# Statistics and roots of the last group of batches, moved across a stage boundary

## What was changed

The statistics (`bn_stats`, `bn_aggr`) of the last group, its slot roots and its row roots are taken out of the stage of the dense experts. They are computed in the slot stage instead: on VectorE at the end of period -1 (`late_statistics`), behind the first group's slots and ahead of its diagonal, and on GpSimd at the end of period -1 (`late_roots`), behind the low halves of unit 0. The tile `rsq` with the sums of squares is kept across the barrier. The counts of the stage's semaphores are moved up by the ten operations, and the last group's first slots wait for them.

```diff
--- before.py
+++ after.py
@@ -1018,7 +1018,7 @@
     pw = ctx.enter_context(nc.psum_tensor("pw", [P, DC * D], F32))
     rows = sb("rows", [KP, 2, KT, D])
     sqr = sb("sqr", [KP, D])
-    rsq, rms = sb("rsq", [KP, GB * KT]), sb("rms", [KP, GB * KT])
+    rsq, rms = t["rsq"], sb("rms", [KP, GB * KT])
     half_k = sb("half_k", [KP, 1])
     folded = sem("folded")
     su, qk = sem("su2"), sem("qk")
@@ -1149,6 +1149,8 @@
                     x = x_all[:, g * GB + i, :]
                     dve.scalar_tensor_tensor(out=x, in0=py[:S, e % 2, i, :], scalar=gates_all[:, g * GB + i, e:e + 1],
                                              in1=x, op0=ALU.mult, op1=ALU.add).then_inc(added.sem, 1)
+            if isinstance(g, int) and g == NG - 1:
+                return
             for i in range(GB):
                 dve.wait_ge(*added(g, (E0 - 1) * GB + i + 1))
                 dve.sem_inc(apart.sem, 1)
@@ -1239,8 +1241,6 @@
             pool.wait_ge(w_hi.sem, 2 * n + 2)
             pool.tensor_tensor(w2s[1][:, es, :], w2[:, es, :], w2s[0][:, es, :].bitcast(F32), ALU.subtract).then_inc(w_lo.sem, 1)
         groups(pool, body)
-        row_roots(NG - 1)
-        slot_roots(NG - 1)
 
 
 
@@ -1293,6 +1293,7 @@
 
     ones = sb("ones3", [P, P])
     mhalf = sb("mhalf3", [P, 1])
+    rsq, row_ms = t["rsq"], sb("row_ms", [KP, GB * KT])
     cx = [t["cx0"], sb("cx1", [KP, GB, KT, D + 1])]
     cT = [t["cT0"], sb("cT1", [P, GB, DC, KEYS])]
     hT = [sb(f"hT{g}", [P, DC, GN]) for g in range(HB)]
@@ -1356,6 +1357,7 @@
     def is_last(n):
         return is_unit(n) and round_of(n) == ROUNDS - 1
 
+    LATE = 10
     PERIODS = range(-3, UNITS + 3)
     PQ_ORDER = (("ss", 0, 0), ("rb", 0, 0), ("q", 0, 0), ("q", 1, 0), ("sl", 0, 1),
                 ("sl", 1, 1), ("fin", 0, -1), ("fin", 1, -1))
@@ -1660,6 +1662,8 @@
             if 2 * g + j:
                 before = ("sl", 0, n) if j else ("sl", 1, [m for m in range(n) if is_first(m)][-1])
                 dve.wait_ge(*pq_done(*before))
+            if g == NG - 1 and j == 0:
+                dve.wait_ge(rt_up, LATE)
             for q in range(2):
                 b = g * GB + 2 * j + q
                 m = dve.tensor_scalar(sl[:, q, :], x_all[:, b, :], mean[:, b:b + 1], roots[:, 0, b:b + 1], ALU.subtract, ALU.mult)
@@ -1809,6 +1813,13 @@
             dve.scalar_tensor_tensor(out=hT[group(n) % HB][:, c, :], in0=tz[:, c, :], scalar=0.5, in1=nn[:, c, :],
                                      op0=ALU.mult, op1=ALU.add).then_inc(h_up, 1)
 
+        def late_statistics():
+            for i in range(GB):
+                dve.bn_stats(st[:, i, :], x_all[:, (NG - 1) * GB + i, :]).then_inc(fs_up, 1)
+            for i in range(GB):
+                dve.wait_ge(fs_up, i + 1)
+                dve.bn_aggr(mv[:, 1, i, :], st[:, i, :]).then_inc(fm_up, 1)
+
         def finish(n, j):
             if not is_last(n):
                 return
@@ -1820,10 +1831,10 @@
             dve.wait_ge(fa_up, 2 * g + j + 1)
             for q in range(2):
                 dve.bn_stats(st[:, 2 * j + q, :], x_all[:, g * GB + 2 * j + q, :]).then_inc(fs_up, 1)
-            if g >= 2 and j == 0:
-                dve.wait_ge(rt_up, 7 * (g - 1))
+            if g and j == 0:
+                dve.wait_ge(rt_up, LATE + 7 * (g - 1))
             for q in range(2):
-                dve.wait_ge(fs_up, GB * g + 2 * j + q + 1)
+                dve.wait_ge(fs_up, GB * (g + 1) + 2 * j + q + 1)
                 dve.bn_aggr(mv[:, g % 2, 2 * j + q, :], st[:, 2 * j + q, :]).then_inc(fm_up, 1)
 
         for n in PERIODS:
@@ -1885,6 +1896,8 @@
             update_hi(n, 2)
             update_hi(n, 3)
             update_lo(n, 2)
+            if n == -1:
+                late_statistics()
 
     @block.gpsimd
     def _(pool):
@@ -1931,22 +1944,45 @@
             g = group(n)
             at = slice(g * GB, (g + 1) * GB)
             half, var = mhalf[:S, 0:1].to_broadcast([S, GB]), mv[:, g % 2, :, 1]
-            pool.wait_ge(fm_up, GB * (g + 1))
+            pool.wait_ge(fm_up, GB * (g + 2))
             pool.tensor_scalar(tmp[:, 0, :], var, LN_EPS, None, ALU.add).then_inc(rt_up, 1)
-            pool.wait_ge(rt_up, 7 * g + 1)
+            pool.wait_ge(rt_up, LATE + 7 * g + 1)
             pool.tensor_tensor(roots[:, 0, at], tmp[:, 0, :], half, ALU.pow).then_inc(rt_up, 1)
-            pool.wait_ge(rt_up, 7 * g + 2)
+            pool.wait_ge(rt_up, LATE + 7 * g + 2)
             pool.tensor_tensor(tmp[:, 1, :], var, roots[:, 0, at], ALU.mult).then_inc(rt_up, 1)
-            pool.wait_ge(rt_up, 7 * g + 3)
+            pool.wait_ge(rt_up, LATE + 7 * g + 3)
             pool.tensor_tensor(tmp[:, 2, :], tmp[:, 1, :], roots[:, 0, at], ALU.mult).then_inc(rt_up, 1)
-            pool.wait_ge(rt_up, 7 * g + 4)
+            pool.wait_ge(rt_up, LATE + 7 * g + 4)
             pool.tensor_scalar(tmp[:, 3, :], tmp[:, 2, :], RMS_EPS, None, ALU.add).then_inc(rt_up, 1)
-            pool.wait_ge(rt_up, 7 * g + 5)
+            pool.wait_ge(rt_up, LATE + 7 * g + 5)
             pool.tensor_tensor(roots[:, 1, at], tmp[:, 3, :], half, ALU.pow).then_inc(rt_up, 1)
             pool.tensor_copy(mean[:, at], mv[:, g % 2, :, 0]).then_inc(rt_up, 1)
 
         pool.memset(blank[:, 0:2 * D], 0.0).then_inc(blanked, 1)
         pool.memset(blank[:, 2 * D:], 1.0).then_inc(blanked, 1)
+        def late_roots():
+
+            at, rows = slice((NG - 1) * GB, NG * GB), slice((NG - 1) * GB * KT, NG * GB * KT)
+            half, var = mhalf[:S, 0:1].to_broadcast([S, GB]), mv[:, 1, :, 1]
+            pool.tensor_scalar(row_ms[:], rsq[:], 1.0 / D, RMS_EPS, ALU.mult, ALU.add).then_inc(rt_up, 1)
+            pool.wait_ge(rt_up, 1)
+            pool.tensor_tensor(row_root[:, rows], row_ms[:], mhalf[:KP, 0:1].to_broadcast([KP, GB * KT]), ALU.pow).then_inc(rt_up, 1)
+            pool.wait_ge(rt_up, 2)
+            pool.tensor_tensor(row_rms[:, rows], row_ms[:], row_root[:, rows], ALU.mult).then_inc(rt_up, 1)
+            pool.wait_ge(fm_up, GB)
+            pool.tensor_scalar(tmp[:, 0, :], var, LN_EPS, None, ALU.add).then_inc(rt_up, 1)
+            pool.wait_ge(rt_up, 4)
+            pool.tensor_tensor(roots[:, 0, at], tmp[:, 0, :], half, ALU.pow).then_inc(rt_up, 1)
+            pool.wait_ge(rt_up, 5)
+            pool.tensor_tensor(tmp[:, 1, :], var, roots[:, 0, at], ALU.mult).then_inc(rt_up, 1)
+            pool.wait_ge(rt_up, 6)
+            pool.tensor_tensor(tmp[:, 2, :], tmp[:, 1, :], roots[:, 0, at], ALU.mult).then_inc(rt_up, 1)
+            pool.wait_ge(rt_up, 7)
+            pool.tensor_scalar(tmp[:, 3, :], tmp[:, 2, :], RMS_EPS, None, ALU.add).then_inc(rt_up, 1)
+            pool.wait_ge(rt_up, 8)
+            pool.tensor_tensor(roots[:, 1, at], tmp[:, 3, :], half, ALU.pow).then_inc(rt_up, 1)
+            pool.tensor_copy(mean[:, at], mv[:, 1, :, 0]).then_inc(rt_up, 1)
+
         pool.memset(mhalf[:], -0.5).then_inc(made, 1)
         pool.memset(ones[:], 1.0).then_inc(made, 1)
         pool.wait_ge(made, 2)
@@ -1959,6 +1995,8 @@
             change(n, 1)
             add_squares(n + 2)
             slot_roots(n + 2)
+            if n == -1:
+                late_roots()
 
 
 
@@ -2420,6 +2458,7 @@
             t.update({name: sb(slots, name, shape) for name, shape in SLOT_WEIGHTS.items()})
 
             t.update({name: sb(slots, name, [KP, B * KT]) for name in ("row_root", "row_rms")})
+            t["rsq"] = sb(slots, "rsq", [KP, GB * KT])
             t.update({"cx0": sb(slots, "cx0", [KP, GB, KT, D + 1]), "cT0": sb(slots, "cT0", [P, GB, DC, KEYS])})
             t.update({"gates": sb(slots, "gates", [S, B, E0]), "b1": sb(slots, "b1", [P, E0])})
             with ExitStack() as own:
```

## What the kernel has to compute

```python
x = x + _L0_xattn_ref(_layernorm(x), ctx_1024, ctx_1024, mask, ...)
x = x + _L0_ffn_ref(_layernorm(x), ...)              # 8 dense experts, gated top 2
x = x + _L1_xattn_ref(_layernorm(x), ctx_1024, ...)  # slots, 3 rounds
x = x + _L1_ffn_ref(_layernorm(x), ...)              # 8 experts, one per row

def _layernorm(x, axis=-1, eps=1e-05):
    m = jnp.mean(x, axis=axis, keepdims=True)
    v = jnp.var(x, axis=axis, keepdims=True)
    return (x - m) / jnp.sqrt(v + eps)

def rmsnorm(x, w, eps=1e-6):
    return x * jax.lax.rsqrt(jnp.mean(x * x, axis=-1, keepdims=True) + eps) * w

# _L1_xattn_ref
Pn = rmsnorm(P, input_norm_w)
k_proj, v_proj = Pn @ Wk.T, Pn @ Wv.T
for _ in range(3):
    sn = rmsnorm(slots, slot_norm_w)
    q_proj = sn @ Wq.T
    ...                      # scores, softmax over slots, updates, GRU cell
```

## Where the time went without the edit

| | |
|---|---|
| time before, median of 3 runs | 1068.86 us (1065.23 to 1069.37) |
| the profiled execution's own time | 1066.08 us |
| its span in the profile | 1064.1 us |
| TensorE (PE) busy | 941.8 us, 89% |
| VectorE (DVE) busy | 707.7 us, 67% |
| ScalarE (ACT) busy | 522.7 us, 49% |
| GpSimd (POOL) busy | 458.0 us, 43% |
| mean granted TensorE clock | 0.943 |

### One profiled run, no edit

One profiled execution on the slowest core, in us unless ns is written; L12 is line 12 of the kernel. 1 busy time (PEld: TensorE's weight loads), 2 busy tenths in 40 slices (PEclk: granted clock), 3 DMA queues, 4 the chain that ended last, 5 costly groups with the idle time before them and its releaser, 6 DMA issues. The chain is left out here.

```text
span 1064.1 us, 23573 instructions
## 1 busy us (share of the span) xinstructions
PE 941.8 (89%) x7500; PEld 797.6 (75%) x7501; DVE 707.7 (67%) x2145; ACT 522.7 (49%) x1515; POOL 458.0 (43%) x637
## 2 busy tenths in 40 slices
PE   2999999999999789968989999999999945099997
PEld 1888888888887478956878889989988934056664
DVE  1789999999988386755456678776667757033332
ACT  1788888888888257733333343434333334012111
POOL 6576776776763457851022221123222053501111
PEclk9999999999999699988999999999999965599999
DMA  9201001001000142118930023200000044511220
GB/s 277 71 18 35 19 21 32 19 23 30 18 2 2 43 134 85 59 47 174 178 114 1 1 64 95 75 1 2 1 1 1 1 158 163 173 33 59 62 64 26
DMA packets 45181, 63.38 MB, mean 60 GB/s; under 512 B 6255, under 2 KB 35408, under 8 KB 45074
## 3 DMA queue, kind: packets, MB, share of 16 engines
q1 hardware_dynamic: 42786, 56.51, 18.8%
q0 software_dynamic: 2288, 5.52, 1.6%
HBM read 50.98 MB, written 11.95 MB: 59 GB/s over the span
## 5 line engine op out<-in xcount | busy, mean ns | idle before, releaser
L508 ACT ACTIVATE cx<-cT,nmax 112x375 f32<-112x375 f32 x256 | 153.3, 601 | 10.5 <-DVE nmax L635 7.9
L627 DVE CUSTOM_DVE_ANT_0 cT<-ps,maskf 112x375 f32<-112x375 f32 x256 | 128.0, 541 | 11.2 <-PE ps L309 10.6
L322 PE MATMUL pt<-ident,cx 112*125 112x112 f32 x768 | 122.5, 283 | 3.3 <-ACT cx L508 1.5
L322 PEld LDWEIGHTS pt<-ident,cx 112*125 112x125 f32 x768 | 100.8, 188 | 26.3 <-issue 17.3
L1926 POOL TENSOR_TENSOR tr<-hT,wihT 128x448 f32<-128x448 f32 x24 | 28.1, 1170 | 211.3 <-ACT wihT L1633 211.3
L1606 ACT ACTIVATE e<-pc,nb,kr 125x112 f32<-125x112 f32 x144 | 62.0, 442 | 53.9 <-DVE nb L1714 53.9
L2145 PE MATMUL e_ph<-e_up,e_xT 128*128 x168 | 81.5, 610 | 1.8 <-DVE e_xT L2326 1.8
L2220 ACT ACTIVATE e_th<-e_ph 128x512 f32<-128x512 f32 x21 | 12.5, 597 | 136.7 <-PE e_ph L2145 136.7
L1474 PEld LDWEIGHTS pc<-qT,cT 128*125 128x125 f32 x576 | 68.2, 189 | 3.3 <-ACT e L1606 1.2
L2391 POOL DMA_INDIRECT out_dram<-e_ysb,e_xt x21 | 20.4, 974 | 116.7 <-DVE e_ysb L2333 116.7
L1485 PE MATMUL pu<-cx,e 125*112 125x257 f32 x288 | 70.4, 381 | 0.0
(11 more groups left out here) (322 smaller groups left out, 2731.0 us busy)
## 6 DMA issues: line engine op xcount, KB each, us to landing
e_up<-in_up_dram SPq DMA_DIRECT2D x8, 1024.0 KB, 12.7
ctxT<-in_ctxT_dram SPq DMA_DIRECT2D x16, 375.0 KB, 3.0
rows<-in_ctx_dram SPq DMA_DIRECT2D x16, 375.0 KB
cx<-in_ctx_dram SPq DMA_DIRECT2D x48, 125.0 KB
cT<-in_ctxT_dram SPq DMA_DIRECT2D x16, 375.0 KB
rows_by_place<-hsq SPq DMA_DIRECT2D x1, 5386.5 KB, 44.5
e_xt<-rows_by_place SPq DMA_DIRECT2D x21, 256.5 KB, 2.7
down<-in_down_dram SPq DMA_DIRECT2D x8, 512.0 KB, 8.3
```

The lines of the kernel that those rows point to most:

```text
L322: m = pe.transpose(pt[:KP, j % 2, kt * S:(kt + 1) * S], ex[:, i % RING, kt * KP:(kt + 1) * KP], ident[:S, :S])
L508: act.activation(ex[:, i % RING, :], sm[:, i % RING, :], ACT.Exp, bias=nmax[par][:, i % H:i % H + 1], accum_out=esum[par][:, h:h + 1]).the ...
L627: dve.tensor_tensor_reduce(sm[:, i % RING, :], ps[:S, j, 0:KEYS], maskf[par][:], 1.0, -3.4028234e38, ALU.mult, ALU.max, mx[par][:, i % H:i ...
```

## A guess before measuring

Only one short chain of operations at the barrier between two stages was taken to bound the kernel where the change acts: 1068.9 - 5.8 (boundary) - 0.5 (clock) + 0.3 (moved work) = 1062.9 us, range 1059 to 1066.5.

## Measured

About level: a run takes 0.37% less time than it did.

| | before | after |
|---|---|---|
| median | 1068.54 us (20 runs) | 1063.84 us (20 runs) |
| ratio | | 0.9963, 95% interval 0.9948 to 0.9978 |
| profiled execution | 1066.08 us, span 1064.1 | 1063.94 us, span 1062.2 |
| TensorE busy in the span | 941.8 us | 946.0 us |
| mean granted TensorE clock | 0.943 | 0.942 |

What follows compares the result with a forecast made beforehand.

Steps and rivals of the forecast that it cites:

- the likeliest band: Whole kernel: faster by over 0.5%, chance 0.62, against 0.34 for within 0.5% and 0.04 for slower.
- The main cause of the gain: Ahead of the barrier before the slot stage: taking out the last four batches' statistics and GpSimd's small operations saves 5.8 us.
- The slack of the moved work: Head of the slot stage: statistics of 1.8 us fit ahead of the diagonal, GpSimd's chain fits idle time; at most 0.5 us.
- The 0.3 us that my sum held for this work: Slot stage: the sum added 0.3 us for the moved statistics and GpSimd chain, though the text counted nothing for either.
- The clock term: TensorE behind the barrier: a shorter idle gap removes some low-clock stretch, worth 0 to 2 us, counted as 0.5 us.
- later stages keep their distances and shift as a whole: Stages behind the boundary: they move earlier as a whole with unchanged distances; no term in the sum.

## Looking back

### Why the prediction was right about the boundary and wrong about what followed

I forecast 1062.9 us, in a range of 1059 to 1066.5; it took 1063.84. The range held, but the gain was oversized: 6 us of forecast against 4 us measured (ratio 0.9963, 0.9948 to 0.9978), and the likeliest band, faster by over 0.5%, was missed. That the range held is in part luck: it was wide enough to take a term of 2.8 us that the prediction didn't have.

**The main cause of the gain was right.** The change took the last group's statistics and roots, a chain of small operations, out from ahead of the barrier between two stages. The chain stood alone between the last add and the barrier. It took 6.50 us from the add's end to the first slots before and 0.66 us after: 5.84 us removed, where I had read off 5.8. It was a true critical stretch: TensorE's last matmul ahead of the barrier had ended 1.7 us before the last add did, and the other engines waited for the one at work.

**The slack of the moved work was right.** The statistics (1.4 us and 0.36 us on VectorE, partly overlapping) pushed the diagonal, which must be spread by TensorE ahead of the first query matmuls, 1.6 us back; the spread still ended 0.66 us ahead of the queries, and these started 7.58 us behind the first slots, against 7.53. The 0.3 us that my sum held for this work wasn't needed. With the late work taken out altogether the kernel took 1063.97 us, beside 1064.89 with it, at intervals of 2 us and more: no difference that can be measured, and at most 0.3 us in the trace.

**The clock term was small, as counted, but is not resolved.** I counted 0.5 us for a shorter stretch at the lower level (1.2 GHz). The low stretch around the barrier did get shorter: read in windows of 1 us, it lasted 17.1 us in both profiles with the old order of work, and 10.2 us in five and 13.7 us in one of the six with the new order. 5.84 us of that is the idle time that went. What the rest is worth the traces can't tell: counted from the first slots, VectorE scaled the second half of the first queries at 11.91 and 12.39 us with the old order, and at 11.60 to 12.44 us with the new one. The pair compared here gives 0.3 us, less than that scatter.

**The step that failed was "later stages keep their distances and shift as a whole".** They kept their order, but not their speed: the slot stage's steady stretch, from its third unit to the last stage, took 326.07 us before and 328.90 after. The sum had no term for it. The change reserves a small tile ahead of the weights and another ahead of the slot stage's own tiles, and so moves these two families by 64 and by 128 bytes. That alone slows the matmuls of the slot stage's gates from medians of 361 to 363 ns to medians of 364 to 372 ns, and their distance from start to start from 200.2 ns to 203.6. Order of work and addresses were each tried alone. The old order of work at the new addresses took 1071.84 us beside 1068.21, a ratio of 1.0035 (1.0017 to 1.0053), with a steady stretch of 328.83 us. The new order at the old addresses took 1061.92 us, a ratio of 0.9937 (0.9917 to 0.9957), with one of 326.17 us. So the sum is 5.8 us from the boundary less 2.8 us from the addresses: 3.0 us, or 3.3 with the 0.3 us for the clock, and either is inside the measured interval of 2.3 to 5.6. Two runs more showed what of the addresses counts: with the stage's own tiles moved 64 bytes and the weights left, the matmuls were slow (367 and 372 ns); with both moved 64 bytes they were fast (360 and 363 ns). It is the distance between the two families that counts.

**The single pair of profiles misleads by itself.** Their spans differ by 1.9 us only: 5.8 from the boundary, less 2.8 from the addresses, less 1.6 that the stages ahead of the boundary took longer after (the last add ended at 469.76 against 468.15), less 0.3 in the last stage, plus 0.8 by which the slot stage's head was shorter. The 1.6 us don't follow the change: the last add ended at 469.71 with the old order at the new addresses and at 470.39 with the new order at the old ones, and at 467.19 to 470.95 over the eight profiles. The 0.8 us at the head, where 62.5 to 68.1 us were seen, are scatter too.

### What to carry to other kernels

A chain of small operations ahead of a barrier was worth its full length here, as no other engine worked beside it and its results were wanted late; read it as the time from the last real producer's end to the first instruction behind the barrier. A tile that must outlive its stage moves every tile behind it: where a stage is bound by matmuls end to end, compare the medians of the same matmul before and after, and reserve new small tiles at the other end of the memory or last, so that a test of the order of work isn't one of the layout as well. Which distances are slow isn't known; three layouts beside the first were tried, so measure instead of guessing. Run the old order at the new addresses when a gain comes out short without any new wait.

### What the runs showed of the hardware

- Moving the slot stage's own tiles, the streamed ones of the gates' 128x448 matmuls among them, by 64 bytes against the weights changed these matmuls' medians from 361 to 363 ns to 364 to 372 ns, their distance from start to start from 200.2 ns to 203.6, and a period of 30.0 us with TensorE full to one of 30.2 or 30.4; moving both by 64 bytes left them at 360 to 363 ns, 200.3 ns and 30.0 us. Over the stage that was 2.8 us, 0.26% of the kernel. The query matmuls with other weights went the other way, from some 205 ns to 202 to 204 ns.
- The effect was the same on two chips and in every profile of each layout: the steady stretch took 326.1 to 326.2 us in three profiles at the old distance, and 328.8 to 329.4 in four at a distance greater by 64 bytes; a fifth, of 331.3 us, had 2.5 us more in one period with a mean clock of 0.94.
- A barrier of all engines between two stages took 0.65 to 0.69 us from the end of the last arriving operation to VectorE's first instruction behind it, in all eight profiles.
- Around that barrier TensorE's granted clock lay at its lower level for 17.1 us where TensorE had sat idle for 9.3 us (two profiles), and for 10.2 to 13.7 us where it had sat idle for 3.4 us (six profiles).
